# Clearing a phase's semaphores inside the next phase instead of in a program between them

**Profiler page.** One profiled execution on the slowest core, in us unless ns is written; L12 is line 12 of the kernel. 1 busy time (PEld: TensorE's weight loads), 2 busy tenths in 40 slices (PEclk: granted clock), 3 DMA queues, 4 the chain that ended last, 5 costly groups with the idle time before them and its releaser, 6 DMA issues. The chain is left out here.

```text
span 1270.8 us, 27743 instructions
## 1 busy us (share of the span) xinstructions
PE 988.6 (78%) x8908; PEld 650.7 (51%) x8908; DVE 819.4 (64%) x1770; ACT 690.8 (54%) x1325; POOL 580.8 (46%) x793
## 2 busy tenths in 40 slices
PE   3789653999867988888882555199999599999987
PEld 1456431777763544444431343188888345555553
DVE  1566241766658999999942776132323699999992
ACT  1356343877623777677762555022222277777775
POOL 3467537010113565565551466411110367777775
PEclk9899676999995999999985776599999699999999
DMA  4321042577662222222201344456665112211111
GB/s 134 108 51 51 26 112 81 159 210 215 195 187 78 81 70 68 72 75 62 73 23 33 108 125 118 140 159 195 184 192 163 43 44 54 55 53 51 51 45 30
DMA packets 151735, 126.30 MB, mean 99 GB/s; under 512 B 23760, under 2 KB 134272, under 8 KB 151648
## 3 DMA queue, kind: packets, MB, share of 16 engines
q1 hardware_dynamic: 141904, 107.05, 29.6%
q0 software_dynamic: 8016, 17.71, 4.9%
q10 hardware_dynamic: 1728, 0.46, 0.2%
HBM read 77.83 MB, written 44.70 MB: 96 GB/s over the span
## 5 line engine op out<-in xcount | busy, mean ns | idle before, releaser
L2089 ACT ACTIVATE attend_probs<-attend_attend_ps 128x512 f32<-128x512 f32 x640 | 351.2, 600 | 161.6 <-PE attend_attend_ps L2163 154.1
L2163 PE MATMUL attend_attend_ps<-attend_q,attend_ks 50*128 50x512 f16 (+3 forms) x1024 | 236.9, 308 | 19.3 <-ACT attend_probs L2089 17.3
L2052 POOL TENSOR_SCALAR_AFFINE_SELECT attend_probs<-attend_probs 128x512 f32<-128x512 f32 x256 | 158.2, 635 | 159.9 <-ACT attend_probs L2089 158.9
L2131 PE MATMUL attend_attend_ps<-attend_ks,attend_q 48*128 48x512 f16 (+3 forms) x1024 | 191.5, 317 | 25.5 <-DMA attend_ks<-k_stack 16.2
L2176 PE MATMUL attend_attend_ps<-attend_probs,attend_vals 128*32 128x512 f32 (+3 forms) x2048 | 181.3, 451 | 0.0
L2258 DVE TENSOR_REDUCE attend_neg_max<-attend_attend_ps 128x2 f32<-128x1024 f32 x128 | 155.0, 1211 | 9.8 <-PE attend_attend_ps L2143 9.8
L2143 PE MATMUL attend_attend_ps<-identb,stairs 64*128 64x128 bf16 (+1 forms) x1280 | 144.5, 213 | 0.0
L2163 PEld LDWEIGHTS attend_attend_ps<-attend_q,attend_ks 50*128 50x128 f16 x1024 | 71.0, 94 | 116.0 <-ACT attend_probs L2089 93.0
L2260 DVE TENSOR_REDUCE attend_neg_max<-attend_attend_ps 128x2 f32<-128x768 f32 x128 | 121.8, 952 | 9.0 <-PE attend_attend_ps L2143 8.2
L2143 PEld LDWEIGHTS attend_attend_ps<-identb,stairs 64*128 64x128 bf16 x1280 | 105.9, 100 | 17.5 <-issue 4.7
L1800 DVE TENSOR_TENSOR experts_hidden<-experts_experts_ps,experts_gate 128x512 f32<-128x512 f32 x39 | 27.0, 692 | 135.9 <-ACT experts_gate L1779 135.9
(11 more groups left out here) (319 smaller groups left out, 1956.8 us busy)
## 6 DMA issues: line engine op xcount, KB each, us to landing
experts_w_in<-in_L_ffn_w_dram SPq DMA_DIRECT2D x78, 176.0 KB, 2.4
q_stack<-middle_parts SPq DMA_DIRECT2D x24, 256.0 KB, 3.3
k_stack<-middle_parts SPq DMA_DIRECT2D x24, 256.0 KB, 3.6
attend_q<-q_stack SPq DMA_DIRECT2D x64, 96.0 KB, 2.2
attend_ks<-k_stack SPq DMA_DIRECT2D x64, 96.0 KB, 2.2
middle_w_in<-in_L_ffn_W_dram SPq DMA_DIRECT2D x23, 256.0 KB, 2.7
middle_w_out<-in_L_ffn_W_dram SPq DMA_DIRECT2D x23, 256.0 KB, 3.1
experts_rows<-sorted POOLq DMA_DIRECT2D x39, 128.0 KB, 2.5
```

The costliest lines, as they stand in the source:

```text
L2052: pool.affine_select(out=block_, in_=block_, compare_op=ALU.is_ge, fill=0.0, base=0, pattern=[[0, GH], [1, P]], channel_multiplier=-1).the ...
L2089: act.activation(probs[:, u.par, 2 * c + side, :], ps[:, PROB + side, :], ACT.Exp, scale=SCALE ** -2)\
L2131: pe.matmul(ps[:, bank + side, col:col + (qt + 1) * P], q[rows(side, KR), g, pair, qt * P:(qt + 1) * P], ks[rows(side, KR), g, pair, 0:(qt ...
L2163: mm = pe.matmul(ps[:, PROB + side, col:col + S - kt * P], ks[rows(side, KM), g, pair, kt * P:(kt + 1) * P], q[rows(side, KM), g, pair, kt ...
```

**Timings so far.**

| what | value |
|---|---|
| time, median of 3 runs | 1273.16 us (1270.72 to 1274.39) |
| time of the profiled execution | 1272.35 us |
| its span, first to last instruction | 1270.8 us |
| TensorE matmul busy | 988.6 us (78%) |
| VectorE busy | 819.4 us (64%) |
| ScalarE busy | 690.8 us (54%) |
| GpSimd busy | 580.8 us (46%) |
| mean granted TensorE clock | 0.894 |
| last event of setup's own barrier on SyncE | 15.0 us |
| same for mix0 | 163.7 us |
| same for middle0 | 379.1 us |
| same for attend0 | 682.2 us |
| same for middle1 | 814.1 us |
| same for experts1 | 992.8 us |
| same for attend1 | 1270.4 us |

**Task.**

```python
xn = _layernorm(x)
x = x + _L0_attn_ref(xn, ...) + _L0_ffn_ref(xn, ...)
xn = _layernorm(x)
x = x + _L1_attn_ref(xn, ...) + _L1_ffn_ref(xn, ...)
```

```python
scores = jax.nn.softmax(x2d @ gate_w.T, axis=1)
top_scores, sel = jax.lax.top_k(scores, 2)
...
h = jax.nn.silu(xe @ w1[e]) * (xe @ w3[e])
out = out + h @ w2[e]
```

**Patch.** The semaphores of a phase are held in a stack of their own and given back only after the next phase has been written. So two neighbouring phases have different numbers. SyncE clears those of the phase behind it as the first thing in the next phase's program. After the last phase there is still a block that clears. Buffers are given back as before.

```diff
-def phase_resources(nc, ctx, phase):
+def phase_resources(nc, ctx, k, phase):
...
-    numbers = []
-
-    def clear():
-        with nc.Block() as block:
-            @block.sync
-            def _(sp):
-                for n in sorted(numbers):
-                    if n - 1 not in numbers:
-                        end = n
-                        while end in numbers:
-                            end += 1
-                        sp.sem_clear(range(n, end))
-
-    ctx.callback(clear)
+    held, numbers = ExitStack(), []
+    k.held.append((held, numbers))
 
     def signal(name, per=1, by=1):
-        sem = ctx.enter_context(nc.semaphore(f"{phase}_{name}"))
+        sem = held.enter_context(nc.semaphore(f"{phase}_{name}"))
...
+def clear(sp, numbers):
+    for n in sorted(numbers):
+        if n - 1 not in numbers:
+            end = n
+            while end in numbers:
+                end += 1
+            sp.sem_clear(range(n, end))
+
+
+def clear_past(sp, k):
+
+    if len(k.held) > 1:
+        clear(sp, k.held[-2][1])
...
         @block.sync
         def _(sp):
+            clear_past(sp, k)
...
+        k.held = []
         for phase in phases or PHASES:
             phase(nc, k)
+            if len(k.held) > 1:
+                k.held[-2][0].close()
+        with nc.Block() as block:
+            @block.sync
+            def _(sp):
+                clear(sp, k.held[-1][1])
+        k.held[-1][0].close()
```

More of the change, by code:

```diff
@@ L201, in phase_resources @@
     return sb, banks, signal
+def clear(sp, numbers):
[8 more added lines that the diff above has]
+        clear(sp, k.held[-2][1])
 def setup(nc, k):
     with ExitStack() as ctx:
-        sb, banks, signal = phase_resources(nc, ctx, "setup")
+        sb, banks, signal = phase_resources(nc, ctx, k, "setup")
         wraw = sb("wraw", [P, 14, D])
@@ L413, in mix0 @@
     with ExitStack() as ctx:
-        sb, banks, signal = phase_resources(nc, ctx, "mix0")
+        sb, banks, signal = phase_resources(nc, ctx, k, "mix0")
         zeros = sb("zeros", [P, ROWS * D // P])
@@ L868, in middle1 @@
     with ExitStack() as ctx:
-        sb, banks, signal = phase_resources(nc, ctx, "middle1")
+        sb, banks, signal = phase_resources(nc, ctx, k, "middle1")
         z_tile = sb("z_tile", [P, 4, QT, D])
@@ L1310, in middle0 @@
     with ExitStack() as ctx:
-        sb, banks, signal = phase_resources(nc, ctx, "middle0")
+        sb, banks, signal = phase_resources(nc, ctx, k, "middle0")
         xn = sb("xn", [P, 2, QT, D])
@@ L1704, in experts1 @@
     with ExitStack() as ctx:
-        sb, banks, signal = phase_resources(nc, ctx, "experts1")
+        sb, banks, signal = phase_resources(nc, ctx, k, "experts1")
         rows = sb("rows", [P, RING, 2, D])
@@ L1877, in attend @@
     with ExitStack() as ctx:
-        sb, banks, signal = phase_resources(nc, ctx, f"attend{layer}")
+        sb, banks, signal = phase_resources(nc, ctx, k, f"attend{layer}")
         q = sb("q", [P, RING, HP, S], F16)
```

**Outcome.** Slower: a run takes 0.81% more time than it did.

The change makes the kernel slower: 1282.39 us, median of 10 runs (1278.32 to 1287.48), against 1272.11 us for the kernel before, median of 10 runs too (1270.19 to 1275.07; the three runs named further up are among them). The ratio is 1.0081, 95% interval 1.0063 to 1.0099. The profiled execution took 1282.23 us, its span is 1280.7 us.

The account below looks back on a forecast made before the run. The prediction took the attend phases as most of the time and unchanged, with only boundaries gaining: 1.8 - 0.3 = 1.5 us off 1273.16. It forecast 1271.6 us, 8 times in 10 between 1269.2 and 1274.2.

Parts of the forecast that it names:

- The sum of the six programs: At six phase boundaries: each clearing program removed saves about 0.3 us, together 1.8 us.
- clears that would come ahead of loads: At phases opening with a SyncE load: clears now done first give back 0.3 us over the kernel, an estimate.
- Six small waits less do not change any steady loop: In the phases' loops: removing the six small waits changes no steady loop, so no time there.
- the attend phases do not gain: In attend0 and attend1, most of the time: what follows the boundaries keeps its order, so no gain.
- The rival that was named: At phase starts: instructions not at hand, some 0.5 us more per phase than saved, 1276 us; slower by over 0.3%: 0.06.

**Why the prediction was wrong.**

**The sum of the six programs** was put at 1.8 us (six times 0.3), less 0.3 for clears that would come ahead of loads. This part was right in kind, and near in size. From barrier event to the next phase's first working instruction 0.34 to 0.50 us went away at each of six places, 2.3 us in all, more than 0.3 each. Something did come back at the four phases that open with a load of SyncE: the load gained only 0.22 to 0.24 us. Reckoned by the first loads, the six programs were worth 1.7 us. Nothing larger came back: with the clears inside the phases but programs and barriers kept between them, the kernel took 1272.02 us, ratio 0.9999 to the kernel before (0.998 to 1.0019), and attend1 277.2 us.

**"Six small waits less do not change any steady loop", and "the attend phases do not gain"**: this is the step that failed. The prediction put the loops at nothing, without a reason, as if a loop cost what its instructions cost, wherever they stand. The runs showed 16.7 us more in attend1 and 3.6 us less in attend0. What goes away on TensorE is not only waits but also instructions, two recorded ones at each of six boundaries (a DRAIN and an EVENT_SEMAPHORE), and attend1's loop stands 12 earlier.

**The main cause of the measured 10 us** is attend1's loop on TensorE, which at its new place no longer runs from instructions that are already loaded. Before the change, each branch that closes a turn took 0.2 us and no instructions were fetched in the second and third turn. After it, the two taken branches took 3.7 and 3.6 us, all of the loop's instructions were fetched again (62 transfers of 16 KB in place of 44), and each of the two turns took 71.1 us in place of 62.5. That is 17.2 us. With 12 empty wait instructions ahead of the loop the changed kernel took 1265.14 us, with the same 12 behind it 1280.13. The kernel before, its loop shifted by 244 (that is 256 less 12), got the same stall (branches of 3.4 and 3.8 us, 63 transfers) and 18.4 us more in that phase.

The 8.6 us of a turn come in three parts. The branch is 3.4 us longer (3.6 less 0.2). One matmul later comes a second wait, 3.1 us in the first turn and 2.8 in the second; the transfer at 1116.4 us falls into it, so it fits a wait for the next block. Some 2 to 2.5 us are left, and the clock fits them, though no run separates them: the granted clock had been full (2.4 GHz), fell to half (1.2 GHz) at 1114.15 us, in the first gap, and stayed there for 10.2 us, in which TensorE worked from 1118.7 us on. In the second of these turns it fell at 1185.83 us, again for 10.2 us. The windows view of the changed kernel shows the hole and the clock, here in steps of 4 us (the first pair is TensorE's matmuls, the number behind the last bracket the clock):

```profile
1109.00:1113.00 4.00, 3.16 (x48) 2.26 (x45) 3.27 (x5) 3.03 (x6) 3.65 (x7) 1.00 0.26 62
1113.00:1117.00 4.00, 0.60 (x1) 0.10 (x1) 0.40 (x3) 0.60 (x1) 1.91 (x2) 0.64 0.47 131
1117.00:1121.00 4.00, 2.28 (x13) 1.17 (x15) 1.29 (x2) 0.60 (x1) 0.00 (x0) 0.50 0.01 1
1121.00:1125.00 4.00, 4.00 (x33) 1.64 (x33) 2.17 (x6) 1.61 (x3) 0.63 (x1) 0.58 0.02 4
```

Why 12 instructions do it: a transfer holds 256 instructions (ten of them lie 2570 recorded instructions apart before the change), and 1645 is 6 x 256 + 109. Such a loop lies in 7 blocks of 256 if it starts up to 147 instructions into a block, otherwise in 8. The runs fit this if 7 blocks stay loaded and 8 do not: with the loop at its old place (the kernel before, and the change with 12 instructions put back) it runs, with the loop at -12 or +244 it stalls. These facts put the loop's start before the change at 0 to 11 instructions into a block, at the very edge. The traces have a second sign of it. After each long branch of the changed kernel TensorE ran 6 recorded instructions and then stood in the second wait; in the kernel before with the loop shifted it ran 5, and its trace counts a shift by 245 records, not 244. If the second wait stands where a block ends, the changed loop starts 6 instructions before that end, and started 6 into a block before the change. attend0 has a loop of the same length; by a count of the trace's records it starts 138 instructions (modulo 256) less far on, so 124 into its block before and 118 after, which is inside the bound, and its branches did stay at 0.2 us. That the bound is 7 blocks, and not some other number near it, is worked out and not measured by itself.

The Trainium skill, in "Runtime: NRT & Kernel Launch", section "Instruction fetch mechanics", states that instructions are refilled in blocks of 16 KiB, 256 instructions, that PE's store holds 2048 of them, and that "A taken branch whose target isn't in the current 2-page window forces a DMA fetch of the target page before execution can continue". The size of a transfer and the stall at a taken branch agree with this trace (16 KB; 3.6 us). The window of two pages does not hold for TensorE here, since a loop of 1645 instructions turned without a single fetch before the change. By the Trainium skill's figure of 2048 instructions the store has 8 blocks, an estimate; that one of them is taken up by what is fetched ahead would fit, and is an inference.

**The gain in attend0**, 3.6 us, was not foreseen either. But for 0.4 us it is not earned by fewer barriers. VectorE's instructions moved by 6, a delay of 0.1 to 0.35 us at the end of a turn went away, and a small operation on VectorE that had taken 1.85 to 1.96 us, up to the end of a GpSimd operation, took 0.17 or 0.18. With VectorE alone moved back by 6 the phase took 303.8 us again, and 299.5 without. What makes that delay is open; only its tie to the place is shown. That the small operation waits for GpSimd is read from the ends of the two, 0.04 us apart each time, and not tested.

**The rival that was named**, that without the small programs every phase begins late because its instructions are not at hand, had the right kind of cause and the wrong place: 0.5 us more at the start of each phase, 1276 us. No phase began late; the price was inside one loop, twice, and larger.

The account, with the small programs taken out of the phases: -2.3 us for the six programs, -3.2 in attend0 (3.6 less 0.4), +17.1 in attend1 (16.7 and 0.4), and -1.7 spread over mix0, middle0, middle1 and experts1 that no run explains (by the first loads the six programs would be -1.7 and this rest larger). That is +9.9, the difference of the spans (1270.8 to 1280.7). The idea of the change is sound and its net effect is set by accident of place. With attend1's loop back at its old place it is worth 0.4% (1265.14 us, ratio 0.9957), some 5 us, and of that the larger part is the place of VectorE's instructions in attend0 by the phases' times (3.2 us and more, against 1.7 to 2.3 for the six programs).

**What to carry to other kernels.**

Where a change adds or drops instructions ahead of a long loop, look at the duration of the loop's closing branch and at the number of instruction transfers, before and after; a branch of microseconds instead of 0.2 us, in a trace whose matmuls are the same, is a loop that no longer stays loaded. The start of a loop near that limit can be moved with a few empty instructions at a spot where the engine is idle: here 12 of them saved 17 us. Making the loop shorter should do it too, which no run here tried. And a change that should be worth 2 us cannot be judged by the total alone, since such shifts are worth 4 and 17 us: compare phase by phase between barriers.

**What was not expected of the hardware.**

- A loop of 1645 TensorE instructions turns without fetching, and one block more makes it fetch all of itself on each turn: 9 transfers of 16 KB for each taken branch (62 - 44 = 18 for two), not one.
- The refetch stalls only at the branch and once more, one matmul later (3.6 and 3.1 us); from there on the transfers come about every 10 us, and the trace shows no further stall of this kind.
- The place of instructions matters on VectorE too: at one place it stood idle for 0.42 us at the end of the first turn and for 0.16 to 0.17 us at the later ones, in four kernels alike; 6 instructions earlier it was 0.07 us each time, in three kernels.
- A VectorE operation on 128x16 elements took 0.16 to 0.18 us when it began up to 0.30 us behind the start of GpSimd's indirect DMA, and 1.85 to 1.97 us when it began 0.36 to 0.47 us behind; it then ended 0.04 us after the GpSimd tensor_tensor that follows.
